# Experts' program in one block behind attention, with the unbounded path at the program's end

## The chip, the core and the metric

The kernel runs on one core of one Trainium2 chip. The metric is the device time of one execution in microseconds, lower is better; the figure for a kernel is the median of several runs. The engines are named TensorE (PE, its weight loads PEld), VectorE (DVE), ScalarE (ACT), GpSimd (POOL) and SyncE (SP, which here only issues transfers). Each engine has its own program and they meet through semaphores.

## The reference

One pre-norm transformer layer on `x` of 4 x 2048 x 256 in float32, with 16 heads of 16 and a mixture of 8 experts of which each token uses 2:

```python
def _L0_attn_ref(x, Wq, Wk, Wv, Wo, bo):
    q, k, v = ...                     # x @ W.T, 16 heads of 16
    q = _rope(q); k = _rope(k)
    scores = jnp.einsum('bhqd,bhkd->bhqk', q, k) * SCALE + add_mask   # causal, -10000
    attn = jax.nn.softmax(scores, axis=-1)
    out = jnp.einsum('bhqk,bhkd->bhqd', attn, v)
    return out.transpose(0, 2, 1, 3).reshape(b, n, H * HD) @ Wo.T + bo

def _L0_ffn_ref(x, w1, b1, w2, b2, centroids, w_route):
    logits = cos_scores + route_scores            # to 8 experts
    gates = _top_k_softmax(logits, TOP_K)         # top 2
    h = jax.nn.gelu(jnp.einsum('bsd,edh->bseh', x, w1) + b1, approximate=False)
    expert_out = jnp.einsum('bseh,ehd->bsed', h, w2) + b2
    return jnp.einsum('bse,bsed->bsd', gates, expert_out)

x = x + _L0_attn_ref(_layernorm(x, axis=-1), ...)
x = x + _L0_ffn_ref(_layernorm(x, axis=-1), ...)
```

## The kernel before

The 8192 tokens are cut into 16 chunks of 512 (`NCH`, `CH`). The program is a row of blocks. In a block every engine has its own straight program (`@block.tensor`, `@block.vector` and so on), and at a block's end all five engines meet in a barrier before any of them goes on to the next block.

The blocks are, in order: `load_const`, which loads the identity matrix; `attend`, which projects the chunks and runs attention over 16 groups (4 batches by 4 sets of 4 heads); `attend_unbounded`; and `experts`.

`attend` takes a softmax without subtracting the row's maximum. VectorE computes from the weights whether the scores are bounded so that this is safe, and writes 1 or 0 into `bounded` (semaphore `gram_step` reaches 8). `attend_unbounded` holds a slow, always safe softmax. All its work stands inside `with where(eng, bounded, 0)` (L61): an engine reads the flag from SBUF into a register and branches over the body unless it is 0. TensorE, ScalarE, VectorE and SyncE have such a branch there, GpSimd has no program in that block. With the inputs used here the flag is 1, so the body is never run.

Attention's order is written out by `step_order` and `place`: 544 steps, 34 to a group. In a step TensorE makes scores, ScalarE exponentiates them into one of eight `probs` buffers (L859), GpSimd masks the diagonal ones (L930), and TensorE sums the outputs (L747). When a chunk of a group is finished, VectorE normalises it (`normalise`, L1099 to L1110) and SyncE stores it to `att_dram` (`store_chunk`, L586). While the steps run, the later chunks are projected in small units; in groups 11 to 13 the experts' weights are loaded and split into high and low parts (`weights.load`, `highs`, `lows`). At the end of SyncE's program of that block stands the first load of the experts: inside `where(sp, bounded, 1)` it waits for the weights' low parts and for batch 0's stores, and loads chunks 0 and 1 of attention's output and of `x` (`chunks.load`, L141 and L143). Then it stores the last chunk and waits until all stores have landed.

`experts` opens its first two chunks ahead of its loop: ScalarE casts attention's output (`att_highs`, L1527), GpSimd subtracts to get the low part (`att_lows`, L1591) and adds the bias (`x_and_bias`, L1598), TensorE projects (`projected`, L1413), VectorE adds and normalises (`norm`, L1652 to L1679), TensorE transposes (`turned`, L1424), ScalarE and VectorE spread the result (L1531, L1532, L1644), and the first experts' product follows (`first_product`, L1446). Then a hardware loop (`eng.Fori`, L1379) runs seven turns of two chunks each, and the last two chunks are written out straight.

SBUF is laid out by `Area` objects. The tiles of `experts` are allocated from the start of free memory once attention's are given up.

Of the kernel before, what the change touches and what calls it, by code (L numbers as in the profile page):

```python
# [14 lines left out]
P = 128  # L15
# [23 lines left out]
KEPT = 83968  # L39

# [23 lines left out]
def layer_kernel(nc, x, wqkv, wo, bo, w1, b1, w2, b2, lowest, cent, wr, cos, sin, tri, causal, head_mask, ident, out):  # L64
    ctx = ExitStack()
    with ctx:
# [3 lines left out]
        def sem(name):  # L70
# [22 lines left out]
        groups = attend(nc, ctx, Area(nc, projection, first + KEPT), Area(nc, first + KEPT + 64, last), x, wqkv, cos, sin,  # L93
                        head_mask, tri, ident_sb, bank, bounded, parts_dram, v_dram, att_dram, chunks, weights,
                        (wo, bo, w1, b1, w2, b2, lowest, cent, wr))
        with ExitStack() as s3:
            attend_unbounded(nc, s3, causal, bounded, ident_sb, bank, parts_dram, v_dram, att_dram, groups[1], chunks)
        with ExitStack() as s4:
            experts(nc, s4, chunks, weights, ident_sb, bank, out)
# [33 lines left out]
class ChunkInputs:  # L133

    def __init__(self, sb, loaded, x, att_dram):
        self.att_sb = [sb(f"c_att_sb{u}", [P, KD, CH]) for u in range(2)]
        self.x_sb = [sb(f"c_x_sb{u}", [P, TT, D]) for u in range(2)]
        self.loaded, self.x, self.att_dram = loaded, x, att_dram
# [183 lines left out]

def unit_beside(n):
# [3 lines left out]
    return (i, table.index(at)) if i < LATER and at in table else None  # L327
# [7 lines left out]
def ring_order(steps):  # L335
# [3 lines left out]
    for n in range(len(steps)):  # L339
        entries = [(True, 2 * n + 3), (True, 2 * n + 4)]  # L340
        if unit_beside(n):
            i, kind = unit_beside(n)
            entries.insert(1, (False, i * UNITS + kind))
# [4 lines left out]
def attend(nc, ctx, kept, area, x, wqkv, cos, sin, head_mask, tri, ident_sb, bank, bounded, parts_dram, v_dram, att_dram,  # L348
           chunks, weights, weight_sources):
# [26 lines left out]
    qkv_loaded = [sem(f"b_qkv_loaded{u}") for u in range(2)]  # L376
    groups = [Heads(area, qkv_loaded[0], 0)]
    over_probs, over_heads = Area(nc, area.offset, area.end), None
# [4 lines left out]
    assert area.offset <= top.offset  # L383
    over_heads = Area(nc, top.offset, top.end)
# [5 lines left out]
    sin_sb = kept("sin_sb", [P, N])  # L390
    homes = (kept, over_probs)
# [116 lines left out]

    with nc.Block() as block:
        @block.sync  # L510
        def _(sp):
# [1308 lines left out]
```

## Time and profile before

| | us |
|---|---|
| median of 3 runs | 1679.41 (1679.36 to 1680.47) |
| profiled execution | 1679.83 |
| its span | 1678.0 |
| TensorE busy | 1595.8 (95%) |
| ScalarE busy | 1324.3 (79%) |
| GpSimd busy | 796.1 (47%) |
| VectorE busy | 757.2 (45%) |

The span runs from the first to the last event of the core; 1.83 us of the execution lie outside it. The mean granted clock of TensorE over the span was 0.984 of full. Busy shares are means over two stages: attention, up to about 1162 us, and the experts behind it. A row of the timeline gives the start and duration of a run of like instructions of one engine; a name ending in q (DVEq, SPq) is the engine's sequencer, on whose rows flag reads, branches, drains and barrier events are found. Instructions are listed by their line in the kernel.

### The profile page before, as it was taken

How to read it: one execution, taken by the hardware profiler on the slowest of the kernel's cores; microseconds unless marked ns; L12 is line 12 of the kernel's file. 1: busy time of each engine (PE TensorE's matmuls, PEld its weight loads, DVE VectorE, ACT ScalarE, POOL GpSimd, SP SyncE). 2: the span in 40 equal slices, each digit the busy share in tenths (PEclk: the TensorE clock that was granted, in tenths of full speed). 3: DMA queues.
4: the chain of work that ended last, by engine and by line, in shares of the span. 5: the costliest groups of instructions: out<-in, count | busy, mean ns of one | idle time of the engine just before them, and what ended most of it. 6: DMA issues, size and time to landing. Idle time of an engine off the chain costs nothing. (4 is left out here: it accounts for less than half of the span.)

```text
span 1678.0 us, 32039 instructions
## 1 busy us (share of the span) xinstructions
PE 1595.8 (95%) x11815; PEld 863.6 (51%) x11815; DVE 757.2 (45%) x1778; ACT 1324.3 (79%) x1556; POOL 796.1 (47%) x644
## 2 busy tenths in 40 slices
PE   6899999999999999999999999996699999999998
PEld 5643433344333443334433333332588888888887
DVE  6632433334323343233211221111478878787887
ACT  5689989898998989989999999996455656556563
POOL 3643635446354453554533433332555565555552
PEclk9899999999999999999999999998799999999999
DMA  5996574746747457473574661602111211212101
GB/s 187 326 192 164 110 133 131 134 97 111 136 129 136 98 109 134 130 135 87 106 130 121 98 82 48 98 7 62 51 39 38 66 47 37 75 37 73 40 12 38
DMA packets 82478, 167.20 MB, mean 100 GB/s; under 512 B 10572, under 2 KB 39412, under 8 KB 74676
## 3 DMA queue, kind: packets, MB, share of 16 engines
q1 hardware_dynamic: 82356, 165.57, 44.1%
q8 instruction: 77, 1.26, 0.4%
q14 instruction: 45, 0.37, 0.1%
HBM read 98.41 MB, written 67.11 MB: 99 GB/s over the span
## 5 line engine op out<-in xcount | busy, mean ns | idle before, releaser
L859 ACT ACTIVATE b_probs<-bank 128x1024 f32<-128x1024 f32 x1088 | 1008.6, 1163 | 74.5 <-PE bank L725 73.1
L930 POOL TENSOR_TENSOR b_probs<-b_probs,b_tri 128x512 f32<-128x512 f32 (+1 forms) x320 | 336.8, 1065 | 584.6 <-ACT b_probs L859 584.5
L747 PE MATMUL bank<-b_probs,b_v 128*32 128x512 f32 (+3 forms) x5120 | 582.6, 541 | 13.7 <-POOL b_probs L930 10.1
L725 PE MATMUL bank<-b_q,b_k 48*128 48x512 f32 (+3 forms) x2560 | 439.9, 422 | 10.2 <-DMA b_v<-v_dram 6.7
L725 PEld LDWEIGHTS bank<-b_q,b_k 48*128 48x128 f32 x2560 | 206.4, 185 | 413.1 <-ACT b_probs L859 260.2
L1602 POOL TENSOR_TENSOR c_hid<-c_hid 128x512 fp32r<-128x512 f32 x128 | 165.2, 1292 | 194.1 <-ACT c_hid L1549 194.0
L1099 DVE STREAM_TRANSPOSE b_o<-bank 128x512 f32<-128x512 f32 x64 | 45.9, 717 | 400.8 <-PE bank L747 400.8
L1744 DVE SCALAR_TENSOR_TENSOR c_acc<-bank,c_gates,c_acc 128x256 f32<-128x256 f32 x448 | 191.7, 474 | 68.1 <-PE bank L1457 67.7
L1546 ACT ACTIVATE c_hid<-bank,c_b 128x512 f32<-128x512 f32 x128 | 88.5, 691 | 167.3 <-PE bank L1446 166.5
L747 PEld LDWEIGHTS bank<-b_probs,b_v 128*32 128x32 f32 x5120 | 110.7, 108 | 200.2 <-issue 146.3
L1446 PE MATMUL bank<-c_xnT,c_w 128*128 128x512 f32 x768 | 203.6, 402 | 7.9 <-DVE c_xnT L1644 7.9
L1457 PE MATMUL bank<-c_w,c_hid 128*128 128x256 f32 x1536 | 209.8, 286 | 0.0
L1457 PEld LDWEIGHTS bank<-c_w,c_hid 128*128 128x128 f32 x1536 | 195.8, 189 | 10.1 <-issue 3.1
L1446 PEld LDWEIGHTS bank<-c_xnT,c_w 128*128 128x128 f32 x768 | 137.4, 190 | 35.4 <-issue 7.0
L1081 DVE TENSOR_TENSOR a_cosed<-bank,cos_sb 128x512 f32<-128x512 f32 x44 | 30.4, 692 | 179.0 <-PE bank L652 179.0
L652 PE MATMUL bank<-a_xnT,a_w 128*128 128x512 f32 x384 | 102.8, 407 | 1.5 <-DVE a_xnT L972 1.5
L652 PEld LDWEIGHTS bank<-a_xnT,a_w 128*128 128x128 f32 x384 | 68.1, 188 | 44.6 <-ACT b_probs L859 29.5
L1549 ACT CAST c_hid<-c_hid 128x512 fp32r<-128x512 f32 x128 | 79.7, 623 | 4.1
L1072 DVE CAST a_xnT<-bank 128x512 fp32r<-128x512 f32 x22 | 15.2, 692 | 113.9 <-PE bank L760 113.9
L660 PEld LDWEIGHTS bank<-a_w,a_xnT 128*128 128x128 f32 x384 | 47.7, 190 | 18.2 <-ACT b_probs L859 17.6
L1413 PE MATMUL bank<-c_wo,c_att 128*128 128x256 f32 x384 | 53.6, 291 | 3.0 <-POOL c_att L1591 3.0
L917 POOL TENSOR_TENSOR a_parts<-a_rot,a_parts 128x1024 fp32r<-128x1024 f32 x22 | 53.3, 2422 | 1.8
(131 smaller groups left out, 1165.8 us busy)
## 6 DMA issues: line engine op xcount, KB each, us to landing
parts_dram<-a_parts SPq DMA_DIRECT2D x64, 512.0 KB, 8.3
b_q<-parts_dram SPq DMA_DIRECT2D x90, 256.0 KB, 9.0
b_k<-parts_dram SPq DMA_DIRECT2D x90, 256.0 KB, 18.7
v_dram<-a_v SPq DMA_DIRECT2D x16, 1024.0 KB, 5.1
b_v<-v_dram SPq DMA_DIRECT2D x15, 1024.0 KB, 24.9
a_x<-x SPq DMA_DIRECT2D x16, 512.0 KB, 4.0
att_dram<-b_on SPq DMA_DIRECT2D x256, 32.0 KB, 1.7
c_att_sb<-att_dram SPq DMA_DIRECT2D x16, 512.0 KB, 4.6
```

Source lines behind the costliest of these rows:

```text
L652: mm = pe.matmul(to, w[a][:, k, t * P:(t + 1) * P], xnT[u][z][:, k, :], start=(k + i == 0), stop=(k == KD - 1 and i == 2))
L725: mm = pe.matmul(scores_slot(m)[:, side, part.columns], k_sb[g % 2][of, pair, part.keys], q_sb[g % 2][of, pair, part.tokens], start=True, ...
L747: mm = pe.matmul(bank[2 * HD * j:2 * HD * (j + 1), 6 + half[chunk], part.queries], v_heads[g % 2][:, part.kb, j, :], probs[(2 * n + j // 2 ...
L859: nc.scalar.activation(probs[m % PB][:], scores_slot(m), ACT.Exp, scale=1.0 / HD).then_inc(probs_ready, 1)
L930: nc.gpsimd.tensor_tensor(of, of, tri_sb[:].unsqueeze(2).to_broadcast([P, 2, len(steps[n].masked), P]), ALU.mult).then_inc(probs_masked, 1)
L1413: mm = pe.matmul(bank[:, 4 + t // 2, (t % 2) * D:(t % 2 + 1) * D], att[u][a][:, k, t * P:(t + 1) * P], wo_sb[z][:, k, :], start=(k + i == ...
L1446: mm = pe.matmul(bank[:, e % 2, :], w1_sb[a][:, k, e, :], xnT[u][z][:, k, :], start=(k + i == 0), stop=(k == KD - 1 and i == 2))
L1457: mm = pe.matmul(bank[:, Y_BANKS[m % 3], (t % 2) * D:(t % 2 + 1) * D], hid[a][:, e, t * P:(t + 1) * P], w2_sb[z][:, e, :], start=(i == 0), ...
L1546: nc.scalar.activation(hid32[e % HB][:], bank[:, e % 2, :], ACT.Gelu, bias=b1_sb[:, e:e + 1])\
L1549: nc.scalar.copy(hid[0][:, e, :], hid32[e % HB][:]).then_inc(hid_high, 1)
L1602: nc.gpsimd.tensor_tensor(hid[1][:, e, :], hid32[e % HB][:], hid[0][:, e, :].bitcast(F32), ALU.subtract).then_inc(hid_ready, 1)
L1744: ins = nc.vector.scalar_tensor_tensor(out=acc[u][:, t], in0=bank[:, Y_BANKS[m % 3], (t % 2) * D:(t % 2 + 1) * D], scalar=gates[u][:, t, e ...
```

## The change

`attend_unbounded` and `experts` no longer make blocks of their own. Each returns its engines' programs as functions (`Engines`), and the block of `attend` calls them. Behind its last attention instruction every engine runs the experts' program; then it waits for `gram_step`, reads the flag, and only where it is 0 runs the unbounded attention and the experts a second time (`experts_run.…(…, NCH)`), with semaphore counts continued from 16 chunks. SyncE waits for the stores of `out` at the very end.

The barriers between the stages are replaced by waits: TensorE waits for the last exponentials (`probs_ready`) before its first experts' instruction, ScalarE for the last output matmuls (`steps_summed`) before its first cast, and TensorE for VectorE's copy of the last output (`o_copied`) before `routed`. TensorE's wait for the routing matrix moves from ahead of the first `turned` to ahead of `routed`. SyncE's loads of chunks 0 and 1 move to step 4 of group 14, ahead of the store and the group load at step 5, and lose their branch on the flag. The experts' tiles are placed over attention's buffers by area: small ones between the two head buffers, others over the kept area, the first head buffer, `probs` and the second head buffer.

```diff
@@ attend, SyncE @@
             for n in range(len(steps)):
                 g, at = place(n)
+                if at == 4 and g == GROUPS - 2:
+                    sp.wait_ge(weights.low_ready, 1)
+                    for k in range(2):
+                        sp.wait_ge(o_stored[k], 16 * JH * (NC * NG // 2))
+                    for n in range(2):
+                        chunks.load(sp, n, n)
                 if at == 5 and g >= 1:
...
-            sp.wait_ge(gram_step, 8)
-            with where(sp, bounded, 1):
-                sp.wait_ge(weights.low_ready, 1)
-                for k in range(2):
-                    sp.wait_ge(o_stored[k], 16 * JH * (NC * NG // 2))
-                for n in range(2):
-                    chunks.load(sp, n, n)
             store_chunk(len(finished) - 1)
             for k in range(2):
                 sp.wait_ge(o_stored[k], 16 * JH * len(finished) // 2)
+            experts_run.sync(sp, 0)
+            sp.wait_ge(gram_step, 8)
+            with where(sp, bounded, 0):
+                all_out(sp, 0)
+                unbounded_run.sync(sp)
+                experts_run.sync(sp, NCH)
+                all_out(sp, NCH)
+            all_out(sp, 0)
@@ attend, TensorE @@
             outputs(len(steps) - 1)
+            pe.wait_ge(probs_ready, 2 * len(steps))
+            experts_run.tensor(pe, 0, (o_copied, len(finished)))
+            pe.wait_ge(gram_step, 8)
+            with where(pe, bounded, 0):
+                unbounded_run.tensor(pe)
+                experts_run.tensor(pe, NCH, None)
@@ attend, ScalarE @@
+            act.wait_ge(steps_summed, len(steps))
+            experts_run.scalar(act, 0)
+            act.wait_ge(gram_step, 8)
+            with where(act, bounded, 0):
+                unbounded_run.scalar(act)
+                experts_run.scalar(act, NCH)
@@ attend, GpSimd @@
+            experts_run.gpsimd(pool, 0)
+            pool.wait_ge(gram_step, 8)
+            with where(pool, bounded, 0):
+                experts_run.gpsimd(pool, NCH)
@@ attend, VectorE @@
             normalise(len(finished) - 1)
+            experts_run.vector(dve, 0)
+            dve.wait_ge(gram_step, 8)
+            with where(dve, bounded, 0):
+                unbounded_run.vector(dve)
+                experts_run.vector(dve, NCH)
@@ experts, TensorE, ahead of its loop @@
+        if at == 0:
             pe.sem_inc(xnT_summed, LEAD)
+            pe.wait_ge(weights.cent_step, 4)
...
-            pe.wait_ge(route_ready, 2)
-            turned(0, 0)
...
-            turned(1, 1)
-            routed(0, 0)
-            scored_back(0)
+        turned(pe, at + 1, 1, bank[:, 4:6, :])
+        if at == 0:
+            pe.wait_ge(route_ready, 2)
+            pe.wait_ge(*free)
+        routed(pe, at, 0, bank[:, 2, :])
+        scored_back(pe, at, bank[:, 2, :])
```

How the order of instructions changes is seen on TensorE first, between attention's last output matmuls (L747) and the experts' first transposes (L1483). Before:

```order
L747 MATMUL bank<-b_probs_124,b_v_127 32x128 x2
L509 UNCONDITIONAL_BRANCH
L1214 UNCONDITIONAL_BRANCH [waits barrier_Pool_Activation_PE_DVE_SP_release]
L61 TENSOR_LOAD bounded
L61 ISA x2
L61 COMPARE_AND_BRANCH
...
L1405 UNCONDITIONAL_BRANCH [waits barrier_Pool_Activation_PE_DVE_SP_release]
L1483 MATMUL bank<-ident_sb,c_cent 128x8
```

And the same place after the change, where L771 are the output matmuls and L1430 the projection:

```order
L771 MATMUL bank<-b_probs_124,b_v_127 32x128 x2
L1615 MATMUL bank<-ident_sb,c_cent 128x8 [waits b_probs_ready,c_cent_step]
L1616 MATMUL bank<-ident_sb,c_wr 128x8
L1615 MATMUL bank<-ident_sb,c_cent 128x8
L1616 MATMUL bank<-ident_sb,c_wr 128x8
L1430 MATMUL bank<-c_wo_68,c_att_154 128x256 [waits c_att_ready]
```

Both barriers and the branch between them are gone there. On SyncE, the first loads and the end of its attention program stood like this before, from a store of group 15 on:

```order
L586 DMA att_dram<-b_on_97 16x512 x3
L61 TENSOR_LOAD bounded [waits a_gram_step]
L61 ISA x2
L61 COMPARE_AND_BRANCH
L141 DMA c_att_sb_89<-att_dram 128x2x512 [waits b_o_stored1,b_o_stored0,c_weights_low_ready]
L143 DMA c_x_sb_91<-x 128x4x256
L141 DMA c_att_sb_90<-att_dram 128x2x512
L143 DMA c_x_sb_92<-x 128x4x256
L628 UNCONDITIONAL_BRANCH
L586 DMA att_dram<-b_on_98 16x512 [waits b_o_ready]
```

After the change the loads stand between two stores (L603) and ahead of the loads of group 15's heads (L165):

```order
L603 DMA att_dram<-b_on_97 16x512 x3
L141 DMA c_att_sb_89<-att_dram 128x2x512 [waits b_o_stored1,b_o_stored0,c_weights_low_ready]
L143 DMA c_x_sb_91<-x 128x4x256
L141 DMA c_att_sb_90<-att_dram 128x2x512
L143 DMA c_x_sb_92<-x 128x4x256
L603 DMA att_dram<-b_on_98 16x512 [waits b_o_ready]
L603 DMA att_dram<-b_on_98 16x512 x3
L165 DMA b_q_125<-parts_dram 16x2x2048 [waits b_steps_summed]
```

They moved past a whole group of attention, in front of one chunk's stores and one group's loads. At the program's end, VectorE has this after the change, behind its last additions (L1764), where before its program ended with the additions; the rows from L1216 on are the unbounded path:

```order
L1764 TENSOR_TENSOR c_y_171<-bank,c_acc_169 128x512 [waits c_out_stored1,c_y_added,c_y_summed]
L1764 TENSOR_TENSOR c_y_171<-bank,c_acc_169 128x512 [waits c_y_added,c_y_summed]
L65 TENSOR_LOAD bounded [waits a_gram_step]
L65 ISA x2
L65 COMPARE_AND_BRANCH
L1216 UNCONDITIONAL_BRANCH [waits g_causal_loaded]
```

The flag read and the branch now stand behind the last result on every engine.

## Rows read from the trace of the kernel before

**Rows 1.** The page: busy us (share of the span) xinstructions of an engine.

```profile
PE 1595.8 (95%) x11815; PEld 863.6 (51%) x11815; DVE 757.2 (45%) x1778; ACT 1324.3 (79%) x1556; POOL 796.1 (47%) x644
```

**Rows 2.** Busy time by stretch, of PE, PEld, DVE, ACT, POOL; PEclk; DMA share; GB/s.

```profile
1162.30:1173.10 10.80, 0.00 (x0) 0.00 (x0) 2.11 (x4) 0.00 (x0) 0.04 (x2) 0.58 0.07 17
...
1173.10:1214.60 41.50, 24.92 (x134) 21.14 (x134) 15.56 (x36) 18.07 (x25) 22.61 (x18) 0.74 0.16 52
...
1274.00:1333.70 59.70, 58.26 (x403) 50.84 (x403) 48.64 (x141) 34.64 (x50) 34.22 (x25) 1.00 0.17 53
```

**Rows 3.** Timeline of the gap: start us, us, engine, line, op, names, xcount.

```profile
1161.23 1.07 PE L747 MATMUL bank<-b_probs,b_v 128*32 128x384 f32 x16 [1.61 <-POOL b_probs L930]
...
1162.37 0.72 DVE L1099 STREAM_TRANSPOSE b_o<-bank 128x512 f32<-128x512 f32 x1 [16.10 <-PE bank L747]
...
1164.61 1.74 SPq L586 DMA_DIRECT2D att_dram<-b_on  x4
...
1173.14 2.00 ACT L1527 CAST c_att<-c_att_sb 128x1024 fp32r<-128x1024 f32 x2 [13.62 <-PEq L1188]
...
1174.34 2.38 POOL L1591 TENSOR_TENSOR c_att<-c_att_sb,c_att 128x1024 fp32r<-128x1024 f32 x1 [1.14 <-ACT c_att L1527]
...
1176.77 5.04 PE L1413 MATMUL bank<-c_wo,c_att 128*128 128x256 f32 x24 [2.96 <-POOL c_att L1591]
...
1190.03 1.94 PE L1424 MATMUL bank<-ident_sb,c_xn 128*128 128x128 f32 x8 [8.21 <-issue]
...
1195.24 4.38 PE L1446 MATMUL bank<-c_xnT,c_w 128*128 128x512 f32 x12 [3.28 <-DVE c_xnT L1644]
```

**Rows 4.** Queue instructions by line: duration ns min/median/max, first and last start us.

```profile
L61 PEldq TENSOR_LOAD <-bounded x1: 486/486/486, 1168.1 to 1168.1; - x1
...
L61 PEldq COMPARE_BRANCH  x1: 3610/3610/3610, 1169.0 to 1169.0; - x1
...
L1188 ACTq DRAIN  x1: 86/86/86, 1169.3 to 1169.3; - x1
L1188 SPq DRAIN  x1: 56/56/56, 1171.3 to 1171.3; - x1
...
L1188 DVEq DRAIN  x1: 61/61/61, 1172.8 to 1172.8; - x1
```

**Rows 5.** The same view, VectorE's normalising of a chunk, 1180 to 1300 us.

```profile
L1673 DVE TENSOR_SCALAR c_xn<-c_x,c_mv,c_rstd x18: 398/408/2429, 1186.5 to 1299.4; 128x256 f32<-128x256 f32 x18
```

**Rows 6.** Busy time by stretch, as rows 2, for the granted clock.

```profile
1164.00:1166.00 2.00, 0.00 (x0) 0.00 (x0) 0.58 (x1) 0.00 (x0) 0.00 (x0) 0.51 0.10 24
...
1180.00:1182.00 2.00, 1.81 (x11) 1.60 (x10) 0.07 (x1) 0.00 (x0) 1.45 (x1) 0.72 0.78 255
```

**Rows 7.** Timeline of TensorE at full clock, columns as rows 3.

```profile
1202.28 8.57 PE L1446 MATMUL bank<-c_xnT,c_w 128*128 128x512 f32 x36
...
1210.69 1.03 PE L1424 MATMUL bank<-ident_sb,c_xn 128*128 128x128 f32 x8
...
1226.18 1.68 PE L1413 MATMUL bank<-c_wo,c_att 128*128 128x256 f32 x12
```

**Rows 8.** Timeline of SyncE's queue, stores and first loads.

```profile
1021.50 1.80 SPq L586 DMA_DIRECT2D att_dram<-b_on  x4
...
1043.44 4.02 SPq L165 DMA_DIRECT2D b_q<-parts_dram  x6
...
1149.07 0.41 SPq L141 DMA_DIRECT2D c_att_sb<-att_dram  x1
```

**Rows 9.** The end: a row of the timeline, then queue rows by line.

```profile
1673.39 1.27 DVE L1751 TENSOR_TENSOR c_y<-bank,c_acc 128x512 f32<-128x512 f32 x2
...
L1403 SPq EVENT_SEMAPHORE  x1: 17/17/17, 1677.6 to 1677.6; - x1
...
L1373 DVEq DRAIN  x1: 1101/1101/1101, 1673.6 to 1673.6; - x1
```

**Rows 10.** The loop's branches back on TensorE's queue.

```profile
L1379 PEldq COMPARE_BRANCH  x7: 76/212/234, 1274.0 to 1632.1; - x7
```

More of the change, by code:

```diff
@@ L1 @@
 import math
+from collections import namedtuple
 from contextlib import ExitStack
@@ L39 @@
 KEPT = 83968
+Engines = namedtuple("Engines", "sync tensor scalar gpsimd vector")
 def done(n):
@@ L92, in layer_kernel @@
                              att_dram)
[L93 to L99, printed above, removed]
+        attend(nc, ctx, Area(nc, projection, first + KEPT), Area(nc, first + KEPT + 64, last), x, wqkv, cos, sin,
+               head_mask, tri, causal, ident_sb, bank, bounded, parts_dram, v_dram, att_dram, chunks,
+               Area(nc, chunks.end, first + KEPT), weights, (wo, bo, w1, b1, w2, b2, lowest, cent, wr), out)
 class Area:
@@ L390, in attend @@
     sin_sb = kept("sin_sb", [P, N])
+    over_both.end = over_probs.end
+    experts_run, experts_out_stored = experts(nc, ctx, chunks, weights, ident_sb, bank, out,
+                             {"between": between, "kept": behind_chunks, "first": over_first,
+                              "probs": Area(nc, over_probs.offset, over_probs.end),
+                              "second": Area(nc, over_heads.offset, over_heads.end)})
+    unbounded_run = attend_unbounded(nc, ctx, causal, ident_sb, bank, parts_dram, v_dram, att_dram, groups[1], chunks,
+                                     over_both)
     homes = (kept, over_probs)
@@ L1288, in sem, with experts @@
+    return Engines(sync, tensor, scalar, None, vector)
+def experts(nc, ctx, chunks, weights, ident_sb, bank, out, areas):
     def sem(name):
@@ L1324, in experts @@
     hid32 = [sb(f"c_hid32{i}", [P, CH]) for i in range(HB)]
-    hid = [sb(f"c_hid{i}", [P, E, CH], F32R) for i in range(2)]
+    hid = [areas["second"](f"c_hid{i}", [P, E, CH], F32R) for i in range(2)]
     passed = sem("c_passed")
@@ L1626, in _, with body @@
-            over_chunks(body)(pool)
-        @block.vector
-        def _(dve):
+        att_lows(pool, at, 0)
+        x_and_bias(pool, at, at // 2, 0)
+        att_lows(pool, at + 1, 1)
+        roots(pool, at)
+        x_and_bias(pool, at + 1, at // 2, 1)
+        for e in range(E):
+            low(at, e)
+            if e == 1:
+                roots(pool, at + 1)
+        def body(i, u, chunk, n, ahead):
+            for e in range(E):
+                if e == 5 and ahead >= 2:
+                    roots(pool, n + 2)
+                if ahead >= 1:
+                    low(n + 1, e)
+                if e == 0 and ahead >= 2:
+                    att_lows(pool, n + 2, u)
+                if e == 2 and ahead >= 2:
+                    x_and_bias(pool, n + 2, i + 1, u)
```

828 lines of the change are left out of this document (400 added, 428 removed).

## The prediction

> **What bounds the kernel now.** I read the page's busy shares first. TensorE is busy 95% of the span and ScalarE 79% [rows 1]: two stages bounded by different engines, so a local saving only counts if it lies where TensorE, or ScalarE in attention, stands still and nobody works ahead. The slices of the page show one such place, at about 1160 to 1205 us, between attention and the experts. I cut it with the busy-time table [rows 2]: from 1162.30 to 1173.10 TensorE and ScalarE do nothing at all for 10.80 us; from 1173.10 to 1214.60 TensorE works 24.92 of 41.50 us while the experts' first chunk is opened, at a mean granted clock of 0.74; and one turn of the experts' steady loop, 59.70 us, has TensorE busy 58.26 us. Behind the opening the experts are therefore bound by TensorE, with every later instruction hanging on the opening's end: whatever is taken off the 10.80 us moves the whole rest of the program forward, one for one, as there is no slack to swallow it.
>
> The timeline [rows 3] gives the chain through the gap. The last output matmuls run from 1161.23 for 1.07 us, so they end at 1162.30. VectorE takes their result at 1162.37 and has normalised it by 1164.61, when SyncE begins to issue the last stores, until 1164.61 + 1.74 = 1166.35. ScalarE's first cast of the experts stands at 1173.14. From there: GpSimd's subtraction at 1174.34, the projection on TensorE at 1176.77 (5.04 us), its transposes at 1190.03, the first experts' product at 1195.24. What lies between 1162.30 and 1173.14 is told by the queue rows [rows 4]: behind the first barrier TensorE reads the flag, 486 ns from 1168.1; its branch then takes 3610 ns, from 1169.0; the drains behind the branches stand at 1169.3 (ScalarE), 1171.3 (SyncE) and 1172.8 (VectorE, the last). So 5.8 us go to the last normalising, its stores, their landing and the first barrier, 4.7 us to flag and branch, and 0.3 us to the second barrier.
>
> **The change, part by part.**
>
> *The gap.* Both barriers and the branch between the stages go. The first cast now waits for the last output matmul alone. How soon an engine wakes on that event is in [rows 3]: VectorE does 0.07 us after it. I place ScalarE's cast at 1162.38 instead of 1173.14: minus 10.76 us. What is late next is the same chain as before, cast to subtraction to projection (1176.77 - 1173.14 = 3.63 us), so TensorE's projection starts at 1166.01. Its four small transposes for the routing matrix run at once behind the outputs and do not matter. The last normalising and its stores, on the path before, now lie beside the opening: VectorE's first task for the experts comes after the projection, at about 1171.1, and it is free at 1164.6. SyncE now waits for the stores before it loads chunk 2. They had landed before the flag was read at 1168.1, and that load also wants GpSimd's first subtraction and its first addition, some 1163.6 + 2.4 + 2.4 = 1168.4 (an estimate that gives the addition the subtraction's 2.38 us), so that wait costs nothing.
>
> *GpSimd beside VectorE.* The first subtraction (from 1163.58) now overlaps VectorE's last normalising, which it did not before. How dear such an overlap can be shows in [rows 5]: of 18 instructions of one kind on VectorE, median 408 ns, one took 2429 ns, about the length of one GpSimd instruction (2.38 us). VectorE losing 2 us here is covered: it has 6.5 us of room. GpSimd would wait for VectorE 1164.61 - 1163.58 = 1.0 us at the most. Bounds 0 to +1.0 us; I take +0.1, as of VectorE's short instructions it would meet one. The Trainium skill (SBUF — State Buffer, "SBUF: two separate sides") says that the port pair shared by VectorE and GpSimd is an exclusive lock, held for a whole instruction; the 2429 ns row agrees. By that rule GpSimd waits for the instruction under way, by rows a part of 1.0 us, and the sum moves by no more.
>
> *TensorE's clock.* The granted clock is 0.51 of full, the lower of its two levels, from 1164 on [rows 6], 1.7 us after the last output matmul; it is back at full within 1180 to 1182 (mean 0.72), while the projection runs. With TensorE idle from about 1162.8 to 1166.0 in the new kernel I expect the same fall and nearly the same rise, at the projection's end, then the same low stretch while the normalisation runs. Then this term is 0. Its other bound is an opening wholly at full clock: 24 projection matmuls cost 5.04 us at the low level and 2 x 1.68 = 3.36 at the full one, the eight transposes 1.94 against 1.03, the first twelve products 4.38 against 12/36 of 8.57 = 2.86 [rows 3, 7]: 1.68 + 0.91 + 1.52 = 4.1 us. A rise that falls worse against the work costs at most about 1 us. I take 0 and keep -4.1 to +1.0.
>
> *The first loads.* The four transfers that SyncE issued from 1149.07 on [rows 8] move up to step 4 of group 14. They wait for the weights' low parts, which VectorE makes at step 12 of group 13, and for stores of batch 0, long landed. In SyncE's order they stand right behind the stores issued at 1021.50 to 1023.30, 20 us ahead of group 15's loads at 1043.44 [rows 8]. Queued behind them are one chunk's stores and those loads, which then have a whole group to land. Issued at 1149.07 they were in SBUF long before they were wanted at 1173.14 already, so moving them gains nothing: 0.
>
> *The steady loop.* The body of the experts' loop has the same instructions in the same order on every engine: 0 per turn, if code is fetched as before (see the rivals).
>
> *The end.* Before, VectorE's last additions end at 1673.39 + 1.27 = 1674.66, SyncE stores the result, sees it landed at 1677.6, and the span ends at 1678.0 [rows 9]. Now every engine reads the flag and branches over the unbounded path and the second run of the experts. From [rows 4], flag read to drain: SyncE 1171.3 - 1168.1 = 3.2 us; VectorE 1172.8 - 1168.1 = 4.7 us; TensorE 1169.0 + 3.6 - 1168.1 = 4.5 us. In the old time scale SyncE has issued the store at about 1674.7 + 0.5 = 1675.2 (an issue takes 0.41 us [rows 8]) and is through at 1678.4, the landing at 1677.6 hidden beneath it; VectorE is through at 1678.3 if its sequencer reads the flag while the last addition runs (its drain began at 1673.6), at 1679.4 if it waits for that; TensorE, whose last work feeds VectorE's, earlier. With 0.2 us of barrier: an end at 1678.6 to 1679.6 instead of 1678.0. I take +1.2 us, towards VectorE's waiting. Bounds: 0 if the branches find their code as ScalarE's did (0.4 us), and +5.5 us if the fetch takes twice as long, for the part skipped is longer: on TensorE the unbounded path and a second run of the experts, not the unbounded path alone.
> The Trainium skill (Runtime: NRT & Kernel Launch, "Instruction fetch mechanics") says that a taken branch whose target is outside the sequencer's current window stalls until the target page is fetched. It speaks against the change, which keeps such branches and puts them on the end; TensorE's 3610 ns and VectorE's like pause agree, ScalarE's 0.4 us shows that not every one pays.
>
> *Sum.* -10.76 + 0.1 + 0 + 0 + 1.2 = -9.5 us against the profiled execution of 1679.83 us (span 1678.0 and 1.83 around it): 1670.4. The median of the runs is 1679.41, 0.4 below that execution, so I forecast 1670.0 us.
>
> **Rivals.**
>
> *A: the clock stays up, or rises early.* For it: the idle stretch shrinks from 10.8 to about 3.3 us. Against it: the clock fell 1.7 us after the last matmul before, when nothing told it how long the gap would be, and the mean of 0.74 over the opening shows it low again behind the projection, where the wait for VectorE stays. Between 1.7 and 4.1 us more: 1666 to 1668.5.
>
> *B: the end costs more.* VectorE and SyncE fetch twice as long, or one behind another: up to 4.3 us above my term, 1672 to 1674.5. For it: larger skips and five engines at once; against it: four branched at once at 1169 too.
>
> *C: the gap is code, not barriers.* If engines stand still before the experts' code because it must be fetched anyway, 3.6 us (TensorE's branch) up to all of the branch's share stays: 1674 to 1679, no change by the measure below. Against it: the code now follows in straight line, and 3.6 us began at a taken branch.
>
> *D, slower: the loop's branch back pays the fetch.* The loops sit elsewhere in each engine's code now. Seven backward branches on TensorE took 76 to 234 ns [rows 10]. Were each to cost what the forward one did, 7 x (3.6 - 0.2) = 24 us would be added, and 1670 + 24 = 1694. It decides from 1.4 us a turn, where 7 x 1.4 eats the 9.5. Against it: all seven were cheap, and TensorE's first one, from 1274.0, stands while its matmuls run on, as busy time of 58.26 us a turn shows.
>
> **How the numbers follow.** Main case 0.70, with a range of its own of 1668.5 to 1671.8; A 0.12; B 0.09; C 0.05; D 0.04. The measurement tells about 0.2%, 3.4 us, from no change: below 1676.0 is faster. Main, A and B are, and a third of C: 0.92. Within: two thirds of C, 0.04. Slower: D, 0.04. The range for 8 in 10 leaves out D, C, half of B above and a small part of A below: 1666.8 to 1672.8.
>
> **What would show it.** ScalarE's first cast within 0.2 us of the last output matmul's end, and the projection 3.6 to 3.8 us behind it; the distance from that cast to the first experts' product still 22 us (a smaller one is A); turns of 59.7 us (a longer one is D); the first loads at about 1025 us and attention's length unchanged; at the end flag reads, a TensorE or VectorE branch of 3.6 us, and 4 to 5 us from VectorE's last addition to the last event instead of 3.3. I am wrong if attention ends elsewhere than at 1162.3, if the first cast waits for anything but the output matmuls, or if an engine's branch at the end outlasts 5 us.

## The result, and the profile after

The changed kernel takes 1670.02 us (median of five runs, 1668.9 to 1671.52) against 1679.69 us (1679.36 to 1680.8, five runs) on the same chip: ratio 0.9942, with a 95% interval of 0.9928 to 0.9957. It is 9.7 us faster, and the forecast of 1670.0 us with its range of 1666.8 to 1672.8 held. The execution profiled is the fastest of the five: 1668.9 us, span 1667.0 us. That is 1.1 us under the median, a point that matters below, where terms are told apart that are no larger.

The busy shares of the page (as rows 1) show hardly a change of work, only a shorter span:

```profile
PE 1592.3 (96%) x11815; PEld 861.3 (52%) x11815; DVE 755.4 (45%) x1778; ACT 1322.8 (79%) x1556; POOL 794.6 (48%) x644
```

The timeline of the gap, which answers to rows 3 (start us, us, engine, line, operation, names, count, idle before and its releaser):

```profile
1159.02 1.07 PE L771 MATMUL bank<-b_probs,b_v 128*32 128x384 f32 x16 [1.61 <-POOL b_probs L966]
...
1160.24 1.99 ACT L1660 CAST c_att<-c_att_sb 128x1024 fp32r<-128x1024 f32 x2 [2.92 <-PE bank L771]
1161.43 2.41 POOL L1417 TENSOR_TENSOR c_att<-c_att_sb,c_att 128x1024 fp32r<-128x1024 f32 x1 [2.38 <-ACT c_att L1660]
1162.40 1.70 SPq L603 DMA_DIRECT2D att_dram<-b_on  x4
1163.89 4.82 PE L1430 MATMUL bank<-c_wo,c_att 128*128 128x256 f32 x24 [3.46 <-POOL c_att L1417]
...
1173.43 3.40 DVE L1465 TENSOR_SCALAR c_xn<-c_x,c_mv,c_rstd 128x256 f32<-128x256 f32 x4 [1.13 <-POOL c_rstd L1436]
1176.89 1.97 PE L1479 MATMUL bank<-ident_sb,c_xn 128*128 128x128 f32 x8 [8.18 <-DVE c_xn L1465]
...
1182.13 5.49 PE L1576 MATMUL bank<-c_xnT,c_w 128*128 128x512 f32 x12 [3.28 <-DVE c_xnT L1746]
```

The last output matmul ends at 1159.02 + 1.07 = 1160.09; ScalarE's cast begins 0.15 us later, released by that matmul's bank. Before it stood 10.84 us behind, released by TensorE's queue (1162.30 and 1173.14 in rows 3). The last stores are issued at 1162.40, beside the opening. TensorE still stands still from the small transposes to the projection at 1163.89, and again from there to 1176.89.

The end, which answers to rows 9: two timeline rows, then queue rows by line (duration ns, minimum, median, maximum, first and last start):

```profile
1660.90 1.27 DVE L1764 TENSOR_TENSOR c_y<-bank,c_acc 128x512 f32<-128x512 f32 x2
1662.26 0.37 SPq L1564 DMA_DIRECT2D out<-c_y  x1
...
L65 PEldq COMPARE_BRANCH  x1: 3376/3376/3376, 1661.1 to 1661.1; - x1
L65 DVEq TENSOR_LOAD <-bounded x1: 547/547/547, 1661.1 to 1661.1; - x1
...
L65 SPq COMPARE_BRANCH  x1: 50/50/50, 1663.5 to 1663.5; - x1
...
L524 SPq EVENT_SEMAPHORE  x1: 17/17/17, 1666.5 to 1666.5; - x1
...
L526 PEldq DRAIN  x1: 73/73/73, 1664.5 to 1664.5; - x1
L526 DVEq DRAIN  x1: 66/66/66, 1664.9 to 1664.9; - x1
```

VectorE's queue reads the flag at 1661.1, while its own last additions still run until 1662.17. TensorE's branch takes 3376 ns. SyncE branches at 1663.5, and its next instruction, the acknowledgement of the stored result, stands at 1666.5. The span ends at 1667.0, 4.8 us behind the last addition; before it was 3.3 us (1678.0 - 1674.66).

Cut into pieces, from the two profiled executions (the second chunk's routing matmuls stand at 1222.64 and 1210.95):

| stretch | before, us | after, us | difference | forecast |
|---|---|---|---|---|
| start of span to the last output matmul's end | 1162.30 | 1160.09 | -2.2 | 0 |
| to ScalarE's first cast | 10.84 | 0.15 | -10.7 | -10.8 |
| to the second chunk's routing matmuls | 49.5 | 50.7 | +1.2 | +0.1 |
| to the last addition's end | 452.0 | 451.2 | -0.8 | 0 |
| to the span's end | 3.3 | 4.8 | +1.5 | +1.2 |
| sum | 1678.0 | 1667.0 | -11.0 | -9.5 |

The -0.8 us lies over 452 us in which each turn has the same work. Between TensorE's first and its seventh branch back lie 6 turns: 1274.0 to 1632.1 before (rows 10) and 1262.2 to 1619.7 after, 59.68 and 59.58 us a turn. The -2.2 us is in attention, which the change does not touch but for the place of four loads. The first experiment asks which of such differences belong to the change.

### The profile page after: what moved, and what is told of

Read it like the earlier page. It is cut to its first block and busy times, and to the rows that moved or that the text cites. A ratio compares the mean times of both kernels' runs of the same rounds, so it can differ in the third digit from the quotient of the medians.

```text
span 1667.0 us, 32017 instructions
## 1 busy us (share of the span) xinstructions
PE 1592.3 (96%) x11815; PEld 861.3 (52%) x11815; DVE 755.4 (45%) x1778; ACT 1322.8 (79%) x1556; POOL 794.6 (48%) x644
## 5 line engine op out<-in xcount | busy, mean ns | idle before, releaser
L771 PE MATMUL bank<-b_probs,b_v 128*32 128x512 f32 (+3 forms) x5120 | 581.9, 540 | 13.7 <-POOL b_probs L966 10.1
L1712 POOL TENSOR_TENSOR c_hid<-c_hid,c_hid 128x512 fp32r<-128x512 f32 x128 | 165.1, 1292 | 195.4 <-ACT c_hid L1678 195.3
L771 PEld LDWEIGHTS bank<-b_probs,b_v 128*32 128x32 f32 x5120 | 110.6, 108 | 200.2 <-issue 146.1
L1430 PE MATMUL bank<-c_wo,c_att 128*128 128x256 f32 x384 | 53.8, 292 | 3.5 <-POOL c_att L1417 3.5
L1430 PEld LDWEIGHTS bank<-c_wo,c_att 128*128 128x128 f32 x384 | 50.7, 196 | 6.4 <-POOL c_att L1417 3.5
```

The source lines that it names most:

```text
L771: mm = pe.matmul(bank[2 * HD * j:2 * HD * (j + 1), 6 + half[chunk], part.queries], v_heads[g % 2][:, part.kb, j, :], probs[(2 * n + j // 2 ...
L1430: mm = pe.matmul(to[:, (t % 2) * D:(t % 2 + 1) * D], att[u][a][:, k, t * P:(t + 1) * P], wo_sb[z][:, k, :], start=(k + i == 0), stop=(k == ...
L1712: nc.gpsimd.tensor_tensor(hid[1][:, e, :], hid32[e % HB][:], hid[0][:, e, :].bitcast(F32), ALU.subtract).then_inc(hid_ready, 1)
```

## The experiments

**Which differences are chance.** The changed kernel again, unchanged.

> The changed kernel once more, in the same call as three variants, as their yardstick. Of the 11.0 us between the two profiled spans I put 1.7 us down to the transfers around 74 us, long before any changed instruction, which landed 0.8 us earlier and brought the clock back earlier. Theory: that is chance from execution to execution, so the new profile shows the attention's end anywhere within 1160 to 1162.5 us, and the median stays at 1669 to 1671 us. Rival: the new layout or the moved loads make attention shorter for good; then the last output matmul again ends at 1160.1 +- 0.3 us and the median repeats 1670.0 with attention 2.2 us shorter than in the kernel before on the same chip.

Measured: 1669.96 us (1668.71 to 1674.06), ratio 0.9938 (0.9924 to 0.9951). The run that was profiled here took 1674.06 us and its attention ended at 1164.62, later than before's 1162.30 and 4.5 us later than in the first profile of the same kernel. In the eight profiles of the changed kernel and its variants attention ends anywhere from 1160.1 to 1164.6 us. So the table's first row is chance. Part of it can be placed. These are TensorE's first score matmuls behind the wait for the values at about 74 us, before and after:

```profile
74.34 1.65 PE L725 MATMUL bank<-b_q,b_k 48*128 48x512 f32 x6 [6.73 <-DMA b_v<-v_dram]
```

```profile
73.66 1.65 PE L749 MATMUL bank<-b_q,b_k 48*128 48x512 f32 x6 [5.89 <-DMA b_v<-v_dram]
```

In the repeated run the same matmuls start at 77.16 us, after a wait of 8.14 us. The granted clock follows: in the busy-time table (PE, PEld, DVE, ACT, POOL, then PEclk, DMA share, GB/s) of 86 to 90 us it is 0.64 before, 1.00 after and 0.50 in the repeated run, in this order:

```profile
86.00:90.00 4.00, 4.00 (x26) 1.39 (x28) 1.38 (x2) 2.35 (x3) 0.44 (x1) 0.64 0.66 167
```

```profile
86.00:90.00 4.00, 4.00 (x44) 1.76 (x40) 1.39 (x3) 3.77 (x4) 0.94 (x1) 1.00 0.74 170
```

```profile
86.00:90.00 4.00, 4.00 (x20) 1.41 (x16) 0.86 (x2) 1.77 (x3) 2.49 (x2) 0.50 0.41 89
```

By 130 us, 1.6 of the 2.2 us between before and after had arisen. The change's own effect is therefore the other rows: -10.7 + 1.2 - 0.8 + 1.5 = -8.8 us in these two executions, against 9.7 us in the medians.

The row of -0.8 us is not chance. All profiles of this study agree on it: from the second chunk's routing to the last addition it takes 452.0, 452.1 and 452.2 us in the kernel before and its two variants, and 451.1 to 451.3 us in all eight profiles of the changed kernel and its variants, a turn 59.7 against 59.6 us. The variants further down exclude single parts of the change: leaving out the block between the stages (452.1) or moving the four loads (452.2) does not bring it, and leaving out the branches at the end (451.3) does not undo it. What is left is the straight program in one block and the new places of the tiles in SBUF; which of them it is was not tried.

The opening's +1.2 us is partly chance. From the cast to the second chunk's routing it takes 50.7 and 50.1 us in the two profiles of the changed kernel, 50.2 and 50.5 in the two variants that change only the end, and 49.5 in both kernels with the old gap (before, and before with the loads moved). So the change makes the opening 0.6 to 1.2 us longer, about 0.9.

One more thing on the sizes that follow. This repeated run and the variants without the block between the stages, with the moved loads and without the end were measured on one chip, where the kernel before had a median of 1680.15 us. The variants with the held cast, the early branch, the unread matmuls and the early opening were measured on another (1679.33), and the one with all together on a third (1679.69), without the changed kernel beside them. For these five the distance from the changed kernel is therefore read from the ratios to the kernel before, 0.9938 and 0.9942 for the changed kernel, and from the profiles; each ratio is known to about 0.0015, 2.5 us.

**What the 10.8 us were made of.** Two kernels divide them from two sides. The first is the kernel before without the block between the stages (it leaves out the unbounded path):

```
-        with ExitStack() as s3:
-            attend_unbounded(nc, s3, causal, bounded, ident_sb, bank, parts_dram, v_dram, att_dram, groups[1], chunks)
```

> The kernel before without its block of unbounded attention: one barrier, no flag read and no branch between the stages except SyncE's early one (it leaves out the path for unbounded scores). Theory: of the 10.8 us gap, 4.7 us flag and branch and 0.3 us the second barrier go, and 5.8 us (normalising, stores, landing, first barrier) stay: 5.0 us faster than before, about 1674.5 us, first cast 5.8 to 5.9 us behind the last output matmul. Rival: the experts' code has to be fetched anyway behind the barrier, in which case 3 to 4 us of it stay and the gain is 1 to 2 us.

Measured: 1674.87 us (1672.87 to 1677.29), ratio 0.997 (0.9958 to 0.9983) to the kernel before at 1680.15 on the same chip: 5.3 us less. Its timeline still has the cast waiting for TensorE's queue at the remaining barrier, 5.84 us behind the last output matmul:

```profile
1160.99 1.07 PE L745 MATMUL bank<-b_probs,b_v 128*32 128x384 f32 x16 [1.61 <-POOL b_probs L928]
...
1167.90 1.99 ACT L1525 CAST c_att<-c_att_sb 128x1024 fp32r<-128x1024 f32 x2 [8.62 <-PEq L507]
```

The second is the changed kernel, in which ScalarE alone waits for the last stores before its first cast:

```
             act.wait_ge(steps_summed, len(steps))
+            for k in range(2):
+                act.wait_ge(o_stored[k], 16 * JH * len(finished) // 2)
             experts_run.scalar(act, 0)
```

> The changed kernel with ScalarE's first cast held until attention's last stores have landed; no barrier and no branch come back. Theory: of the gap that the change removed, the part before the first barrier (5.3 us from the last output matmul to SyncE's view of the landed stores) was a wait for work which nothing needed; put back alone it costs 5.2 to 5.5 us against the changed kernel, about 1675 us, the first cast 5.4 us behind the last output matmul. With e3's remaining 5.8 us it adds up to the gap. Rival: part of this wait hides because GpSimd, TensorE's clock or the later chain have slack; then less than 4 us.

Measured: 1675.05 us (1673.76 to 1677.57), ratio 0.9972 (0.9961 to 0.9984), 5.0 to 5.7 us above the changed kernel by the ratios. The cast stands 5.44 us behind the last output matmul, 5.3 us more than in the changed kernel, and its releaser is now the store itself:

```profile
1162.65 1.07 PE L771 MATMUL bank<-b_probs,b_v 128*32 128x384 f32 x16 [1.61 <-POOL b_probs L968]
...
1169.16 1.99 ACT L1662 CAST c_att<-c_att_sb 128x1024 fp32r<-128x1024 f32 x2 [8.21 <-DMA att_dram<-b_on]
```

So the gap was two things of about equal size: 5.4 to 5.8 us of waiting at a barrier for stores that nothing in the opening needs, and 5.0 us of flag, branch and second barrier. What the remaining barrier costs beyond the stores is the 0.4 us between 5.84 and 5.44, or less.

**The loads that moved.** The kernel before with its four first loads at step 4 of group 14, where the changed kernel has them (and SyncE's conditional block gone):

```
+                if at == 4 and g == GROUPS - 2:
...
+                    for n in range(2):
+                        chunks.load(sp, n, n)
...
-            with where(sp, bounded, 1):
```

> The kernel before with the first loads moved to step 4 of group 14 and without their branch, everything else as before. Theory: no change, within 0.5 us of the kernel before; the loads had 20 us of room. Rival: the 2 MB at 1150 us, or the branch on SyncE ahead of the last store, cost attention's tail something, or the new place delays group 15's heads; then 0.5 to 2.2 us to either side, to be seen in the time from VectorE's reciprocal of group 13's last chunk to the last output matmul.

Measured: 1679.59 us (1678.49 to 1681.18, eleven runs), ratio 0.9995 (0.9986 to 1.0004). The cast still stands 10.8 us behind attention (1161.87 to 1172.68). The term is 0.

**The end.** The changed kernel without the conditional blocks at its end (it leaves out the unbounded path and the second run of the experts):

```
-            with where(sp, bounded, 0):
-                all_out(sp, 0)
-                unbounded_run.sync(sp)
-                experts_run.sync(sp, NCH)
-                all_out(sp, NCH)
```

and the like on the other four engines.

> The changed kernel without the unbounded path and the second run of the experts, and so without flag read and branch at the end (it leaves out the path for unbounded scores, which these inputs never take). Theory: SyncE's flag read and branch from 1662.7 to 1666.6 end 1.5 us after the last result could have been seen as landed; without them the distance from VectorE's last addition to the span's end goes back from 4.83 to 3.3 us: 1.5 us faster than the changed kernel, about 1668.5 us. Rival 1: engines meet the end late for another reason (a slower landing); then nothing changes. Rival 2: VectorE's and TensorE's branches set the end; then the same 1.5 us go, but SyncE's rows would have had slack, which e8 (SyncE's branch alone taken off the end) tells apart.

Measured: 1668.16 us (1667.55 to 1669.76), ratio 0.9931 (0.9918 to 0.9945), 1.8 us under the changed kernel on the same chip. From the last addition to the span's end it takes 3.4 us, as before, where the changed kernel takes 4.8 in one profile and 5.8 in the other (1666.08 to 1671.9); three variants with the same end take 4.7, 4.8 and 4.8. In the profile with 5.8 us SyncE's next instruction stands 4.1 us behind its branch (1667.4 to 1671.5), where it was 3.0 in the first. The end costs 1.3 to 1.5 us in four profiles of five and 2.4 in one, 1.8 in the medians.

Then the same end, made cheaper. SyncE branches before the last store rather than behind it; the store stands behind a second, untaken branch:

```
+                last_store(sp, 0)
                 all_out(sp, 0)
...
+            with where(sp, bounded, 1):
+                last_store(sp, 0)
```

> The changed kernel with SyncE's branch over the unbounded path taken ahead of the last store instead of behind it, while the last chunk is still computed; the last store stands behind a second, untaken branch. The other engines' flag reads and branches stay at the end. Theory: SyncE alone set the end; its flag read and fetch (3.9 us, 1.5 us of it uncovered by the landing) vanish beneath the last chunk, and the distance from the last addition to the end goes to 3.3 to 3.5 us: 1.4 us faster than the changed kernel, as e2, about 1668.5 us. Rival: VectorE's and TensorE's branches (drains at 1664.9 and 1664.5 in the profile) were as late as the landing; then less than 0.5 us is gained.

Measured: 1668.67 us (1666.65 to 1670.52), ratio 0.9935 (0.9919 to 0.9952), 0.5 to 1.2 us under the changed kernel by the ratios, with intervals that overlap. In its profile the end takes 4.3 us. These are its rows, the last additions, the store and the queues:

```profile
1661.23 1.27 DVE L1775 TENSOR_TENSOR c_y<-bank,c_acc 128x512 f32<-128x512 f32 x2
...
1662.61 0.39 SPq L1577 DMA_DIRECT2D out<-c_y  x1
...
L524 SPq EVENT_SEMAPHORE  x1: 17/17/17, 1666.0 to 1666.0; - x1
...
L526 DVEq DRAIN  x1: 66/66/66, 1665.4 to 1665.4; - x1
```

SyncE's pause is gone: it sees the store at 1666.0, when it lands, 3.4 us behind its issue. So SyncE's branch was the last to be through, as expected, but taking it off the end gives back 0.5 us of the 1.4, and not all of it. In size this is nearer to the rival than to the theory, though not by the rival's cause: VectorE is through at 1665.4, before the store is seen. What is left over the 3.4 us has two parts. One is the landing, which took 2.8 to 2.9 us in the kernels without branches at their end and 3.3 to 3.6 us in those with them. The other, 0.4 us, lies behind it: from SyncE's sight of the store to the span's end it takes 0.8 us, where it took 0.4 before; what it is spent on was not tried. The trace has instruction code on two DMA queues beside the last store in the changed kernel (0.07 MB in seven packets from 1655 to 1668). That this makes the store land later was not tried by itself. The gain of 0.5 us in the profile is below what four runs can tell from the changed kernel.

**The clock in the opening.** The changed kernel with 56 more matmuls in three groups whose result nobody reads, on weights already loaded, placed where TensorE stood still:

```
+        idle_work(13)
         for half_of in range(2):
             projected(pe, at, 0, half_of, bank[:, 4 + half_of, :])
+        idle_work(31)
         turned(pe, at, 0, bank[:, 4:6, :])
+        idle_work(12)
```

> The changed kernel with matmuls whose result nobody reads put into TensorE's three idle stretches of the opening: 13 ahead of the projection, 31 ahead of the first transposes, 12 ahead of the first product. It measures rival A, a clock that stays up. Theory: the clock of the opening costs the changed kernel 1.46 us in the projection (4.82 against 3.36), 0.9 in the transposes and 2.6 in the first twelve products (5.49 against 2.86), and with the stretches filled the granted clock reads 1.00 from 1160 on and 4 to 5 us go, less what the filling delays: about 1665.5 us. Rival: the opening hangs on the other engines' times, so that faster matmuls uncover a wait for ScalarE or GpSimd; then 2 us or less.

Measured: 1664.98 us (1664.53 to 1666.61), ratio 0.9915 (0.9899 to 0.9932): 3.9 to 4.5 us under the changed kernel by the ratios. From its timeline, and from its busy-time table for one stretch of the gap:

```profile
1165.38 3.14 PE L1430 MATMUL bank<-c_wo,c_att 128*128 128x256 f32 x24 [0.32 <-POOL c_att L1417]
...
1176.75 1.09 PE L1479 MATMUL bank<-ident_sb,c_xn 128*128 128x128 f32 x8 [1.18 <-DVE c_xn L1465]
```

```profile
1162.00:1164.00 2.00, 2.00 (x10) 1.61 (x10) 1.79 (x5) 1.68 (x2) 1.12 (x1) 1.00 0.00 0
```

The granted clock is 1.00, its upper level of 2.4 GHz. The changed kernel has the lower one of 1.2 GHz in the same stretch, and is nearly back at the upper one only in the second row, behind its first products:

```profile
1162.00:1164.00 2.00, 0.11 (x1) 0.11 (x1) 0.65 (x3) 0.23 (x1) 2.00 (x2) 0.50 0.13 33
...
1188.00:1190.00 2.00, 2.00 (x18) 2.00 (x17) 0.00 (x0) 0.97 (x2) 0.92 (x1) 0.95 0.00 0
```

The projection falls from 4.82 to 3.14 us, the transposes from 1.97 to 1.09, the first twelve products from 5.49 to 3.06. The stretch from cast to routing shrinks from 50.7 to 45.5 us (from 50.1 by the repeated run), and is 4.0 us shorter than the 49.5 of the kernel before. Rival A's mechanism, which did not come about by the change, is thus real and worth 4 to 5 us when it is forced.

**A larger part of the same gap.** In the changed kernel the cast and GpSimd's subtraction still stand between attention and the projection, though the loads of their data were issued some 140 us earlier (from 1021.26). This kernel does the high parts (on VectorE) and the low parts and bias additions (on GpSimd) of both first chunks inside attention's last group:

```
+                if n == EARLY_AT:
+                    pool.wait_ge(steps_summed, group_end[GROUPS - 2] + 1)
+                    early_lows(pool)
...
+                if n == EARLY_AT:
+                    dve.wait_ge(steps_summed, group_end[GROUPS - 2] + 1)
+                    early_highs(dve)
```

> The changed kernel with the first two chunks opened earlier: VectorE makes their high parts and GpSimd their low parts and the additions with the bias inside attention, where GpSimd otherwise waits 14 us for the last masks. Theory: the new head of the opening is cast and subtraction, 3.8 us from the last output matmul to the projection (1160.09 to 1163.89); it goes to 0.3 us, the projection runs at full clock (3.4 us instead of 4.8), and VectorE's normalising meets no addition of GpSimd (2.4 instead of 3.4 us): 3.5 + 1.4 + 1.0 = 5.9 us, less up to 1 us if the clock then falls earlier; about 1664.5 us. Rival: VectorE's and GpSimd's extra work inside attention delays masks or units, attention's end moves by 1 us or more and half of it is lost.

Measured: 1664.13 us (1663.11 to 1665.55), ratio 0.9908 (0.9891 to 0.9924), 5.0 to 5.7 us under the changed kernel by the ratios. The projection starts 0.27 us behind attention's end (1162.19), where the changed kernel needs 3.8 us. But it takes 4.63 us and not the 3.4 expected, as the granted clock falls while it runs:

```profile
1162.46 4.63 PE L1437 MATMUL bank<-c_wo,c_att 128*128 128x256 f32 x24
...
1171.87 1.38 DVE L1472 TENSOR_SCALAR c_xn<-c_x,c_mv,c_rstd 128x256 f32<-128x256 f32 x4 [1.20 <-POOL c_rstd L1443]
```

The earlier start is 3.5 us. Another 2 us come from VectorE's normalising, 1.38 instead of 3.40 us, where 1.0 was expected; the 1.4 us expected of the projection's clock did not come. Why the normalising took so long is seen in the trace of the changed kernel: GpSimd's bias addition of the second chunk and the fourth normalising begin at the same moment, and end almost together. From its timeline, and then grouped by line:

```profile
1174.34 2.34 POOL L1423 TENSOR_TENSOR c_x<-c_x_sb,c_bo 128x1024 f32<-128x1024 f32 x1
```

```profile
L1465 DVE TENSOR_SCALAR c_xn<-c_x,c_mv,c_rstd x4: 406/410/2434, 1173.4 to 1174.4; 128x256 f32<-128x256 f32 x4
```

With that addition moved into attention, none of the four takes over 412 ns.

**All of it.** The hoisted opening, 36 unread matmuls in two of the idle stretches, and the early branch at the end, in one kernel.

> Early opening (e6), filled idle stretches of TensorE (24 matmuls ahead of the transposes, 12 ahead of the first product, none ahead of the projection) and SyncE's branch ahead of the last store (e8) together on the changed kernel. Theory: the three work on separate pieces: e6 gave 5.9 us, e8 1.3 us, and of e7's 5.0 us the part behind the projection stays (0.9 in the transposes, 2.4 in the first products, perhaps 1 in the projection): 10 to 11 us below the changed kernel, 1659 to 1660 us, the opening from the last output matmul to the loop's steady turn 41 us or less. Rival: with e6 the projection starts while the clock is low and the filling comes too late to raise it before the transposes; then 8 us, about 1662 us.

Measured: 1660.41 us (1659.64 to 1662.14), ratio 0.9888 (0.9871 to 0.9904): 19.3 us under the kernel before on the same chip, and 8.4 to 9.1 under the changed one by the ratios, 9.6 by the medians. In the profile the projection is early and at the upper clock:

```profile
1162.31 3.13 PE L1441 MATMUL bank<-c_wo,c_att 128*128 128x256 f32 x24
1165.28 5.63 PE L1632 MATMUL bank<-c_w 128*128 128x512 f32 x24
...
1171.67 1.09 PE L1490 MATMUL bank<-ident_sb,c_xn 128*128 128x128 f32 x8 [0.76 <-DVE c_xn L1476]
```

From the last output matmul to the second chunk's routing it takes 40.3 us, where the changed kernel takes 50.3 to 50.9, the hoisted one 44.8 and the one with unread matmuls 45.6. So in the profiles the gains of hoisting (5.5 to 6.1 us) and of the clock (4.6 to 5.2) nearly add up, to 10.0 to 10.5 us together. Part of this is luck of the execution: up to the projection's end the program is that of the hoisted kernel, in which the clock fell during the projection (4.63 us against 3.13 here), and the unread matmuls come only behind it. This version computes the whole of the reference and is the fastest of the study.

## Why the prediction was right, and where not

- **The gap, -10.76.** Measured -10.69. The wake-up of 0.15 us against the 0.08 assumed is the whole difference. Its division into barrier with stores (5.8), flag and branch (4.7) and second barrier (0.3) held within 0.4 us on both sides: flag, branch and second barrier taken away alone brought the cast 5.0 us forward, the wait for the stores put back alone held it 5.3 us.
- **GpSimd beside VectorE, +0.1.** GpSimd's first subtraction took 2.41 us where it had taken 2.38, and began 1.19 us behind the cast, as before (1.20 us). The term is right. That an overlap of this kind also stood in the normalising, 2 us of it and in both kernels, I had read in rows 5 and used only as a bound.
- **TensorE's clock, 0 with bounds of -4.1 to +1.0.** This step missed by size. The fall came, at both idle stretches, as expected. But the rise fell worse against the work in the first profile: the projection takes 4.82 us instead of 5.04, but the twelve first products 5.49 instead of 4.38, and the second chunk's projection behind them 3.35 instead of 2.98. A later low stretch of before, in which twelve second products took 2.42 us and six first ones 2.40, does not come again (1.69 and 1.56 us); what it gives back, 1.6 us, goes into a wait of TensorE for VectorE's gates that was not there before:

```profile
1207.60 0.61 PE L1596 MATMUL bank<-ident_sb,c_gate_halves 128*24 128x128 f32 x4 [1.60 <-DVE c_gate_halves L1546]
```

  The repeated run had it otherwise: its first products took 4.62 us, its projection 5.44, and a low stretch behind them came again (six first products in 2.65 us). Over the four profiles the opening is 0.6 to 1.2 us longer, about 0.9, which is inside the upper bound but not the 0 that I took. The other bound held: with the clock forced up, the opening is 4.0 us shorter than that of the kernel before, against my 4.1; the larger figures of 4.6 to 5.2 us are counted from the changed kernel, whose opening is the longer one.
- **The loads, 0.** Held, alone (0.9995) and in the change: they are issued at 1021.26.
- **The loop, 0.** Missed by a small amount: a turn is 0.1 us shorter in every profile of the changed kernel, 0.9 us in all from the second chunk's routing to the last addition. The same instructions in the same order were not a sufficient reason for 0, since the change also moves the tiles; the cause stays open. The part of the step that concerns code held. TensorE's branches back take 83 to 235 ns, as rows 10 had them:

```profile
L1409 PEldq COMPARE_BRANCH  x7: 83/215/235, 1262.2 to 1619.7; - x7
```

- **The end, +1.2.** The size is near: +1.5 in the profile, +1.8 in the medians. The step itself was wrong in who comes last. I had VectorE waiting for its last addition before it reads the flag and being the last, and SyncE through in 3.2 us with the landing hidden. In the trace VectorE's queue reads the flag 1.1 us before its additions end and is through at 1664.9. SyncE, which reads it only after it has issued the store, needs 3.8 us from there (1662.7 to 1666.5), not 3.2, and is the last. The landing beside it took 0.5 us more than before, for which the sum had no term; for that reason, and for 0.4 us behind the landing, hiding SyncE's branch gave back only 0.5 us.
- **The sum.** The profiled execution fell 11.0 us below the other, not 9.5: 2.2 us of attention, which are chance, and 0.8 us of the loop, which are not, against 1.1 us more in the opening and 0.3 us more at the end than the sum had. The median, 1670.02, agrees to 0.02 us with a forecast of which three terms (opening, loop, end) were off by 0.3 to 1.1 us and partly cancelled; this is luck, since runs of one kernel spread over 2.6 us and more. By my own sign I would have been wrong, for attention did not end at 1162.3; that sign was badly chosen, as the place of that end varies by more than 4 us from one execution to the next.
- **The rivals.** A: not by this change; the clock was down again by 1162, within 2 us of the last small transposes. B: TensorE's branch took no longer than before (3376 and 3610 ns), but from its flag read SyncE needed 3.8 us, and 4.9 in the repeated run, where it had been 3.2; this made the end 0.3 us dearer than my term, and 1.3 us in that run. C: refuted, the cast stands 0.15 us behind the matmul, so code in straight line cost nothing. Its price was also added up wrongly: all of the branch's 4.7 us would have given 1674.7, not 1679, and so mostly a faster kernel. D: refuted by the row above.

The Trainium skill (Runtime: NRT & Kernel Launch, "Instruction fetch mechanics") says that a taken branch out of the fetched window stalls until its target is there. The traces agree for both places of such a branch: 3610 ns in the gap before and 3376 ns at the end after on TensorE, and 3.0 us on SyncE between its branch at 1663.5 and its next instruction at 1666.5; meanwhile the loop's branches back stay at 83 to 235 ns.

## What to carry to other kernels

Where two stages meet, read the queue rows (drains, flag reads, branches) beside the timeline, and ask of each wait which of its parts the next stage needs: here half of an idle stretch was stores that nothing in the opening needed, half a far branch. Put a far branch where its engine has time, and ahead of the last store rather than behind it. Then look at what the opening still does in series: casts and subtractions on data long loaded can go into the idle time of the stage before, where no cost was seen (attention ended at 1162.2 and 1162.0 us, within its usual spread), and TensorE comes out of a gap at its lower clock unless it is given something to do.

## What the hardware showed that was not expected

- A queue can read a flag and branch while its engine's last instruction still runs (VectorE, 1661.1 against 1662.17), so a branch behind the last result is partly covered.
- 56 matmuls that nobody reads make a kernel about 4 to 5 us faster, as TensorE's granted clock stays at 1.00 through the opening.
- A VectorE instruction of 0.41 us takes 2.43 us where it starts together with a GpSimd addition of 2.34 us.
- The same kernel's attention ended at 1160.09 and 1164.62 us in two executions, which began with a wait for a transfer at about 74 us (5.89 and 8.14 us) and the clock behind it (1.00 and 0.50). A term of 1 us is not to be read from one pair of profiles; but one that comes back in all eleven, as the loop's 0.9 us does, is real however small.
